# Mixer: order of work at the batch boundaries and in the drain

**Profile.** The page is one execution under the profiler, slowest core; times in us unless marked ns, Lnnn a source line. Parts: engine busy times, 40 slices in busy tenths (PEclk is TensorE's granted clock), DMA queues, the critical chain, the costliest instruction groups (busy, mean ns, idle before and its releaser), DMA issues. The chain is left out here.

```text
span 1573.2 us, 20487 instructions
## 1 busy us (share of the span) xinstructions
PE 1472.1 (94%) x6816; PEld 1019.0 (65%) x6816; DVE 1055.5 (67%) x2012; ACT 782.1 (50%) x1679; POOL 481.6 (31%) x522
## 2 busy tenths in 40 slices
PE   5799999999999999889999997899999969999998
PEld 3455545555555555268888885677777748888886
DVE  6778888888888887235454546678787854545444
ACT  2668887888877878412122124555555521221210
POOL 0566667666663321100110104323232320101010
PEclk9789999999999999999999998999999989999999
DMA  8877776676666440070000002000000014000000
GB/s 264 114 136 115 116 127 102 108 135 109 109 109 112 62 61 1 27 306 23 1 1 0 1 1 67 14 1 1 1 1 1 1 46 201 28 1 27 1 27 27
DMA packets 64407, 101.70 MB, mean 65 GB/s; under 512 B 5524, under 2 KB 26780, under 8 KB 64304
## 3 DMA queue, kind: packets, MB, share of 16 engines
q1 hardware_dynamic: 64304, 100.40, 31.0%
HBM read 48.59 MB, written 13.63 MB: 40 GB/s over the span
## 5 line engine op out<-in xcount | busy, mean ns | idle before, releaser
L1140 PE MATMUL bank<-ffn_nH,ffn_wf 128*128 128x512 f32 x768 | 301.4, 392 | 13.4 <-DMA ffn_wf<-ffn_q 13.4
L1140 PE MATMUL bank<-ffn_nL,ffn_wf 128*128 128x512 f32 x768 | 300.7, 392 | 0.0
L1199 ACT ACTIVATE ffn_h<-bank,col 128x512 f32<-128x512 f32 x96 | 66.2, 690 | 408.7 <-PE bank L1140 408.7
L1230 DVE SCALAR_TENSOR_TENSOR ffn_h<-bank,col,ffn_h 128x512 f32<-128x512 f32 x96 | 72.0, 750 | 272.6 <-PE bank L1140 272.6
L715 ACT ACTIVATE att_PT<-bank,coef 128x512 f32<-128x512 f32 x256 | 174.7, 684 | 68.2 <-PE bank L476 67.1
L1087 POOL TENSOR_TENSOR X<-X,ffn_N 128x512 f32<-128x512 f32 x28 | 35.4, 1293 | 558.7 <-DVE ffn_N L1220 558.7
L910 DVE SCALAR_TENSOR_TENSOR att_E<-bank,att_nmax,att_E 128x512 f32<-128x512 f32 x256 | 189.5, 740 | 4.5 <-ACT att_E L673 4.0
L673 ACT ACTIVATE att_E<-bank,att_nmax 128x512 f32<-128x512 f32 x256 | 175.3, 685 | 7.4 <-DVE att_nmax L798 7.2
L460 PE MATMUL bank<-att_Ds,att_Qs 96*128 96x512 f32 x256 | 170.9, 668 | 7.0 <-DVE att_Ab L905 3.4
L798 DVE TENSOR_REDUCE att_nmax<-bank 128x1 f32<-128x512 f32 x256 | 174.1, 681 | 2.2 <-PE bank L448 1.5
L1140 PEld LDWEIGHTS bank<-ffn_nH,ffn_wf 128*128 128x128 f32 x768 | 145.5, 190 | 44.4 <-DMA ffn_wf<-ffn_q 14.0
(11 more groups left out here) (165 smaller groups left out, 2893.8 us busy)
## 6 DMA issues: line engine op xcount, KB each, us to landing
ffn_wf<-ffn_q SPq DMA_DIRECT2D x24, 768.0 KB, 11.9
att_Ks<-att_tmp SPq DMA_DIRECT2D x48, 256.0 KB, 5.8
att_Qs<-att_tmp SPq DMA_DIRECT2D x48, 256.0 KB, 10.2
att_Ds<-att_tmp SPq DMA_DIRECT2D x48, 256.0 KB, 5.8
ffn_q<-wreg SPq DMA_DIRECT2D x36, 256.0 KB, 10.7
X<-x SPq DMA_DIRECT2D x8, 1024.0 KB, 5.5
out<-X SPq DMA_DIRECT2D x16, 256.0 KB, 2.0
wreg<-w_gate SPq DMA_DIRECT2D x12, 256.0 KB, 3.0
```

Of the source, the lines that this page charges most:

```text
L1140: mm = pe.matmul(bank[2 * j + i % 2][:, :], w[:, k, :], part[:, k, :], start=(k == 0 and part is ph["nH"]), stop=(k == KT - 1 and part is ...
```

**Old kernel.**

| quantity | before |
|---|---|
| median of 3 runs | 1574.76 us (1570.96 to 1575.75) |
| profiled execution | 1575.31 us, span of the core 1573.2 us |
| PE busy | 1472.1 us, 94% |
| DVE busy | 1055.5 us, 67% |
| ACT busy | 782.1 us, 50% |
| POOL busy | 481.6 us, 31% |
| mean granted TensorE clock | 0.973 |

**Task.**

```python
def mixer(hidden_states, in_proj_w, gate_proj_w, out_proj_w, conv_w, conv_b, dt_w, dt_b, A_log, Bp, Cp, Dp):
    proj = hidden_states @ in_proj_w.T                     # 512 -> 1024
    gate = jax.nn.sigmoid(hidden_states @ gate_proj_w.T)
    xp = jnp.pad(proj, ((0, 0), (DCONV - 1, 0), (0, 0)))
    conv = conv_b
    for k in range(DCONV):                                 # 4 taps
        conv = conv + xp[:, k:k + L, :] * conv_w[:, k]
    X = jax.nn.silu(conv).reshape(B, L, NHEADS, HEADDIM)
    dt = jax.nn.softplus(jnp.einsum('blhp,hp->blh', X, dt_w) + dt_b)
    decay = jnp.exp(dt[..., None] * -jnp.exp(A_log))
    drive = dt[..., None] * Bp * X
    states = scan(s = decay * s + drive)                   # over the 512 positions
    y = Cp * states + Dp * X
    return (y.reshape(B, L, INNER) * gate) @ out_proj_w.T

x = x + attention(layernorm(x))
x = x + ffn(layernorm(x))
x = x + mixer(layernorm(x), ...)
x = x + ffn(layernorm(x))
```

**Patch.** Three groups of edits, all in the mixer but for one argument of a helper.

- Boundary: all four token tiles are turned in one row in the last step of a batch, between the halves of an output projection (which comes out split by token tiles), and their high and low parts are made two by two around the end of that step; the SiLU of the batch's last tile, the product with the gate, and the output projection are put at other places of the order. Input projections of tiles 1 and 3 go to a free output bank.
- Halves: the high part of the time step is made right after the softplus and the layer norm's scalars, which no longer ask for a table of their own; the low part is a function of its own.
- Drain: it is written out. The last four tiles of output weights are split into the token buffers, which are free by then; the low parts of the last five products are made on VectorE instead of GpSimd, each after the next tile's drive; two spreads stand ahead of an output projection; the turn still stands ahead of the last output projection.

```diff
-        def layernorm_scalar(act, ph, n=0):
-
-            act.preload_act_table_set("natural_log_exp_and_others")
+        def layernorm_scalar(act, ph, n=0, load=True):
+
+            if load:
+                act.preload_act_table_set("natural_log_exp_and_others")
...
+
+                def in_bank(p):
+
+                    return bank[OUT if p in (1, 3) else IN]
+
+                DRAIN = NT - HALF
+
+                def out_part(part, o):
+
+                    if o >= DRAIN:
+                        return ph["n" + part][:, o - DRAIN, :]
+                    return ph["o" + part][:, o % 2, :]
+
+                def product_ready(eng, q):
+
+                    if q < DRAIN - 1:
+                        eng.wait_ge(ph["cb_low"], q + 1)
+                    else:
+                        eng.wait_ge(ph["cb_last"], q - DRAIN + 2)
 
...
-                    def project_out(o):
+                    def project_out(o, ts=range(TT)):
                         b, j = divmod(o, MT)
-                        pe.wait_ge(ph["cb_low"], o + 1)
+                        product_ready(pe, o)
                         pe.wait_ge(ph["o_low"], o + 1)
-                        for t in range(TT):
+                        if o == 0:
+                            pe.wait_ge(ph["convd"], 4)
+                        for t in ts:
                             if j == 0 and b >= 1:
                                 pe.wait_ge(ph["x_out"], TT * (b - 1) + t + 1)
-                            for x, w in (("cbH", "oH"), ("cbH", "oL"), ("cbL", "oH")):
+                            for x, w in (("cbH", "H"), ("cbH", "L"), ("cbL", "H")):
                                 mm = pe.matmul(bank[OUT + t][:, :], ph[x][:, o % NCB, t * P:(t + 1) * P],
-                                               ph[w][:, o % 2, :], start=(j == 0 and (x, w) == ("cbH", "oH")),
+                                               out_part(w, o), start=(j == 0 and (x, w) == ("cbH", "H")),
                                                stop=(j == MT - 1 and x == "cbL"))
                             if j == MT - 1:
                                 mm.then_inc(ph["out_end"], 1)
-                        if j < MT - 1:
+                        if j < MT - 1 and t == TT - 1:
                             mm.then_inc(ph["out_mm"], 1)
...
-                    def project_both(p, q=None, h=None):
-                        if p % MT and p:
+                    def project_both(p, between=()):
+                        if p % MT and p >= 5:
                             pe.wait_ge(ph["convd"], p)
-                        elif p:
+                        elif 2 <= p < 5:
+                            pe.wait_ge(ph["convd"], p - 1)
+                        elif p >= MT:
                             pe.wait_ge(ph["n_low"], KT * (p // MT + 1) - 1)
-                        project(p, 0, bank[IN], ph["in_mm"])
-                        if q is not None:
-                            spread(q)
-                        if h is not None:
-                            time_steps(h)
+                        project(p, 0, in_bank(p), ph["in_mm"])
+                        for f, i in between:
+                            f(i)
...
                     for s, p, q, o in steps():
                         h = half_of(s)
-                        if p is not None and p and p % MT == 0:
-                            b = p // MT
+                        if p is None:
+                            break
+                        if p and p % MT == 0:
                             spread(q)
                             time_steps(h)
+                            project_both(p)
+                        else:
+                            between = [(spread, q)] if q is not None else []
+                            project_both(p, between + ([(time_steps, h)] if h is not None else []))
+                        if p % MT == MT - 1 and p + 1 < NT:
+                            b = s // MT + 1
+                            project_out(o, (0, 1))
+                            turn(b, 0)
+                            turn(b, 1)
+                            project_out(o, (2, 3))
                             turn(b, 2)
                             turn(b, 3)
-                            if o is not None:
-                                project_out(o)
-                            project_both(p)
-                            continue
-                        if p is not None:
-                            project_both(p, q, h)
-                        else:
-                            if q is not None:
-                                spread(q)
-                            if h is not None:
-                                time_steps(h)
-                        if o == NT - 1:
-                            pe.wait_ge(ph["drive"], NT)
-                            pe.wait_ge(ph["decay"], NT)
-                            pe.wait_ge(ph["convd"], NT)
-                            pe.wait_ge(ph["gated"], NT)
-                            pe.wait_ge(ph["normed"], TT * BATCH)
-                            layernorm_turn(pe, ph, 0)
-                        following = s // MT + 1 if p is not None and p % MT == MT - 1 else BATCH
-                        if following < BATCH:
-                            turn(following, 0)
-                        if o is not None:
+                        elif o is not None:
                             project_out(o)
-                        if following < BATCH:
-                            turn(following, 1)
+
+                    spread(DRAIN - 1)
+                    time_steps(NH - 1)
+                    project_out(DRAIN - 2)
+                    spread(DRAIN)
+                    spread(DRAIN + 1)
+                    project_out(DRAIN - 1)
+                    spread(DRAIN + 2)
+                    project_out(DRAIN)
+                    spread(DRAIN + 3)
+                    project_out(DRAIN + 1)
+                    project_out(DRAIN + 2)
+                    pe.wait_ge(ph["drive"], NT)
+                    pe.wait_ge(ph["decay"], NT)
+                    pe.wait_ge(ph["convd"], NT)
+                    pe.wait_ge(ph["gated"], NT)
+                    pe.wait_ge(ph["normed"], TT * BATCH)
+                    layernorm_turn(pe, ph, 0)
+                    project_out(DRAIN + 3)
 
...
                     def out_high(o):
-                        if o >= 2:
+                        if o >= DRAIN:
+                            act.wait_ge(ph["gate_mm"], NT)
+                        elif o >= 2:
                             drained(act, o - 2)
-                        act.activation(ph["oH"][:, o % 2, :], mix_out[:, o % MT, :], ACT.Copy).then_inc(ph["o_high"], 1)
+                        act.activation(out_part("H", o), mix_out[:, o % MT, :], ACT.Copy).then_inc(ph["o_high"], 1)
...
-                        act.preload_act_table_set("natural_log_exp_and_others")
+                        if h < NH - 1:
+                            act.preload_act_table_set("natural_log_exp_and_others")
...
                     for s, p, q, o in steps():
                         h = half_of(s)
-                        if p is not None and p and p % MT == 0:
-                            tokens_high(p // MT)
-                        if p is not None and p and p % MT == 0 and q is not None:
+                        if p is None:
+                            break
+                        if p and p % MT == 0:
                             decay(q)
                             softplus(h)
+                            product_high(q - 1)
+                            out_high(q)
+                            first_tap(p)
                             time_high(h)
-                        if p is not None:
+                        else:
                             first_tap(p)
-                        if p is None or p % MT or p == 0:
                             if q is not None:
                                 decay(q)
                             if h is not None:
                                 softplus(h)
-                        if h is not None and h % 2 == 0:
-                            layernorm_scalar(act, ph, h // 2)
-                        if p is not None and p + 2 < MT:
+                                layernorm_scalar(act, ph, h // 2, load=False)
+                                time_high(h)
+                        if p + 2 < MT:
                             split_high(p + 2)
-                        if p is not None:
-                            act.wait_ge(ph["gate_mm"], p + 1)
-                            if p >= RING:
-                                act.wait_ge(ph["comb"], p - RING + 1)
-                            act.activation(ph["gate"][:, p % RING, :], bank[GATE][:, :], ACT.Tanh, scale=0.5)\
-                                .then_inc(ph["gated"], 1)
-                            act.wait_ge(ph["convd"], p + 1)
-                            if p >= 1:
-                                act.wait_ge(ph["act_x"], p)
```

(146 more changed lines are left out.)

**After the run.** The kernel now needs 1.1% less time.

| quantity | before | after |
|---|---|---|
| median | 1575.26 us (4 runs, 1570.96 to 1578.22) | 1557.8 us (4 runs, 1555.84 to 1560.94) |
| ratio after / before | | 0.9894, 95% interval 0.9878 to 0.9909 |
| profiled execution, span | 1575.31 us, 1573.2 us | 1556.06 us, 1554.2 us |

What follows compares the result with a forecast made beforehand. The prediction took TensorE to bound the mixer's steady steps, with only its waiting to win: 8 us from the halves, 2 from taps and boundaries, 7 from the drain, 17 us in sum, giving 1558 us, between 1550 and 1567.

Steps and rivals of the forecast that it cites:

- the time steps: Halves: TensorE's spread waits 9.3 us for the time step's low part; high part first wins 8 us back.
- the convolution taps and the boundaries: Boundaries and first steps: TensorE's waits for taps, 4.9 us in seven, shrink; net gain 2 us.
- the drain: Last tiles: decay made ahead shortens each tile's loop, and the last softplus comes earlier; 7 us of 38 won.
- The forecast's new wait: Boundaries: a wait for the product, made later now, partly replaces the waits for the taps; net gain 2 us.
- an earlier last softplus: Drain: the last softplus comes earlier and wins 1.5 us of the drain's 7.
- 1.4 for each of four tiles: Drain: a tile takes an estimated 4.4 us instead of 5.85, 5.6 us over four tiles.
- the loop would become VectorE's own work: Drain: with decay made ahead, drive to gate product takes 4.06 us plus a low part of 0.7.
- The way to the other side: Mixer steps: loaded VectorE finishes last, late product holds up output projections and next batch; 1580 us, slower given 0.03.
- The clock: Drain: TensorE's clock, 0.87 before, may stay low and take back a little of the gain.

**Why the prediction was right in sum, and where its terms missed.**

The forecast was 1558 us, 17 less than before: 8 us from the time steps, 2 from the convolution taps and the boundaries, 7 from the drain. Measured were 1557.8 us, 17.5 less by the medians, and 18.1 less in the mixer of the profiled executions, in these three parts about 9.5, 4.7 and 4.0. That TensorE's waits would go and its work stay was right, and so was which of the three is the largest. That the sum came out to within 1 us is luck: two terms were too small, one was too large, and the errors cancelled.

**The main cause: the high part of the time step is made before the tanh functions.** Every four tiles TensorE's spread, which copies the time step over the channels, waited for the low part of the time step, 9.3 us in four waits; the forecast said that 8 of them would go. The stretches of the mixer that hold these waits became 3.5 us (first batch) and 6.0 us (later batches) shorter, 9.5 in all, and with this edit alone in the kernel before they became 9.5 us shorter too. The kernel before ran on ScalarE, around a middle half (start, us):

```profile
1065.49 0.63 ACT L1484 ACTIVATE mix_el<-mix_el 128x512 f32<-128x512 f32 x1
1066.14 1.28 ACT L156 ACT_TABLE_LOAD   x1
1067.44 0.30 ACT L158 ACTIVATE ln_v<-mv,eps 128x4 f32<-128x4 f32 x1
...
1067.99 1.28 ACT L1543 ACT_TABLE_LOAD   x1
...
1070.82 0.62 ACT L1490 ACTIVATE mix_dtH<-mix_el 128x512 fp32r<-128x512 f32 x1
```

and the kernel after:

```profile
1056.59 0.64 ACT L1516 ACTIVATE mix_el<-mix_el 128x512 f32<-128x512 f32 x1
1057.13 0.28 ACT L159 ACTIVATE ln_v<-mv,eps 128x4 f32<-128x4 f32 x1
...
1059.69 0.63 ACT L1522 ACTIVATE mix_dtH<-mix_el 128x512 fp32r<-128x512 f32 x1 [2.04 <-DVE mix_el L1671]
1060.34 1.28 ACT L1576 ACT_TABLE_LOAD   x1
```

From the end of the softplus to the end of the high part it is now 3.1 us instead of 5.3, and ScalarE even waits 2.04 of them for VectorE; two table loads and three operations (two tanh and a product's high part) more stood in between before. One of the loads is left out, the rest is order. The two were not run apart, but in this half the 2.04 us of waiting are longer than the load's 1.28, so that by these rows the new order alone would have done here; in the first batch the same wait is 0.39 us, and there the load that is left out can count too.

Alone, this edit took 6.4 us off the mixer of the profiled execution, and 3.9 off the medians of the kernel (1571.6 us beside 1575.5; by the interval of the ratio, 3.3 to 7.6): TensorE then met VectorE's taps at the boundaries and in the drain, and 3.1 us were given back. The whole change keeps them. For the drain this is shown: in the kernel after with the old drain put back, the drain took 41.5 us instead of 36.7. For the boundary's new order it follows by difference only, as no kernel had it alone.

**Taps and boundaries: forecast 2 us, measured 4.7.** This term was too small. Most of what it left out is the first batch. Its first four tiles took 27.0 us, of which the trace showed only 2.0 us as waits for the taps, in four waits of 0.5; with a second bank for tiles 1 and 3, alone in the kernel before, they took 24.0. A tile then takes 5.44 us, its 24 matmuls at 0.23 us apart, instead of 6.24, so a wait shown as 0.5 us cost 0.8. How that can be is seen at a restart of TensorE, here in the drain of the kernel after:

```profile
1261.67 0.39 PE L1402 MATMUL bank<-mix_nL,mix_cbH 128*128 128x512 f32 x1
...
1261.90 0.39 PE L1402 MATMUL bank<-mix_nH,mix_cbL 128*128 128x512 f32 x1
...
1262.58 0.50 PE L1402 MATMUL bank<-mix_nH,mix_cbH 128*128 128x512 f32 x1 [0.29 <-DVE mix_cbL L1691]
1262.91 0.39 PE L1402 MATMUL bank<-mix_nL,mix_cbH 128*128 128x512 f32 x1
```

In a stream the matmuls start 0.23 us apart (1261.67, 1261.90) though each is shown for 0.39, with an end that the profile models, so a wait counted from the end of the last one leaves out 0.16; and after the wait the second one starts 0.33 later instead of 0.23. Together that is 0.26 us beside the wait of 0.29.

The other 1.6 us come from the three boundaries, 68.3 to 66.7. The forecast counted only the waits for the taps, 1.0 us at each boundary; in the kernel before, the turn of the tokens waited there too, 2.3 us in five waits, and these are gone. Against the kernel with the earlier time step alone, 70.5, the boundaries are 3.8 us shorter. The forecast's new wait, for the product that is made later, did not come at any boundary. What stands there is the old wait for the taps, a little longer, 1.2 us each time instead of 1.0. That wait has more than one reason. In the kernel before it was there with an unstretched skip and gate product:

```profile
1104.37 0.75 DVE L1590 SCALAR_TENSOR_TENSOR mix_st<-wreg,skip,mix_st 128x512 f32<-128x512 f32 x1
1105.16 0.69 DVE L1594 SCALAR_TENSOR_TENSOR mix_st<-wreg,mix_st 128x512 f32<-128x512 f32 x1
...
1110.25 0.50 PE L1342 MATMUL bank<-mix_nH,mix_wH 128*128 128x512 f32 x1 [0.98 <-DVE wreg L1605]
```

In the kernel after TensorE comes earlier, and GpSimd works beside VectorE. From its timeline, at a boundary:

```profile
1093.06 1.30 POOL L1778 TENSOR_TENSOR mix_cbL<-mix_st,mix_cbH 128x512 fp32r<-128x512 f32 x1 [9.33 <-ACT mix_cbH L1545]
1093.16 1.75 DVE L1645 SCALAR_TENSOR_TENSOR mix_st<-wreg,skip,mix_st 128x512 f32<-128x512 f32 x1
...
1094.32 1.75 POOL L1767 TENSOR_TENSOR mix_oL<-wreg,mix_oH 128x512 fp32r<-128x512 f32 x1
...
1094.94 1.67 DVE L1652 SCALAR_TENSOR_TENSOR mix_st<-wreg,mix_st 128x512 f32<-128x512 f32 x1
...
1098.89 0.50 PE L1362 MATMUL bank<-mix_nH,mix_wH 128*128 128x512 f32 x1 [1.22 <-DVE wreg L1663]
```

The skip and the gate product take 1.75 and 1.67 us instead of 0.75 and 0.69, 2 us more in all, just ahead of the taps, and TensorE's 1.22 us of waiting stand behind them. That a quiet GpSimd would remove this wait at a boundary was not tried, and is not shown.

**The drain: forecast 7 us, measured 4.0.** The drain is what is left after the last projections: spreads, scans and output projections of the last tiles. This step failed in size, in both of its parts. The forecast was 1.5 us from an earlier last softplus and 1.4 for each of four tiles, 5.6. That the loop would become VectorE's own work, with the decay made ahead, was right: VectorE's idle time of 1.79 us a tile is gone.

- The head won 0.2 us, not 1.5 (14.2 to 14.0, from the last input projection to the drive of tile 28). The softplus did come earlier: the high part of the time step was ready 9.5 us after the last input projection instead of 11.0. But on VectorE a skip and a gate product now stand between it and the low part, and the low part is stretched to 1.77 us beside a GpSimd subtraction, so that it was ready at 12.5 instead of 12.2 us. TensorE's queue is no earlier either: the product of tile 26 is combined later, behind the SiLU; its low part on GpSimd takes 2.08 us, and the output projection that waits for it 3.31 us stands ahead of the next spread in TensorE's queue, at a low clock for 8 of its 12 matmuls. With tile 26's low part moved to VectorE the head was 14.3 us; with GpSimd's last four subtractions of weights cut to one column it was 15.1, as that output projection ran at the lower clock throughout; with both 13.5.
- The tiles won 3.7 us, not 5.6 (26.4 to 22.7). This is the kernel after:

```profile
1241.68 0.80 PE L1402 MATMUL bank<-mix_oH,mix_cbH 128*128 128x512 f32 x1 [3.31 <-POOL mix_cbL L1778]
...
1244.06 1.77 DVE L1676 TENSOR_TENSOR mix_dtL<-mix_el,mix_dtH 128x512 fp32r<-128x512 f32 x1
...
1247.46 0.75 DVE L1625 SCALAR_TENSOR_TENSOR mix_st<-bank,bc,wreg 128x512 f32<-128x512 f32 x1 [1.02 <-ACT mix_dec L1529]
...
1248.60 5.30 POOL L1767 TENSOR_TENSOR mix_nL<-wreg,mix_nH 128x512 fp32r<-128x512 f32 x3 [3.32 <-ACT mix_nH L1500]
1249.51 1.60 DVE L1645 SCALAR_TENSOR_TENSOR mix_st<-wreg,skip,mix_st 128x512 f32<-128x512 f32 x1
1251.14 1.63 DVE L1652 SCALAR_TENSOR_TENSOR mix_st<-wreg,mix_st 128x512 f32<-128x512 f32 x1
1252.69 0.74 DVE L1625 SCALAR_TENSOR_TENSOR mix_st<-bank,bc,wreg 128x512 f32<-128x512 f32 x1
...
1254.50 0.50 PE L1402 MATMUL bank<-mix_nH,mix_cbH 128*128 128x512 f32 x1 [4.15 <-DVE mix_cbL L1691]
...
1257.01 0.74 DVE L1625 SCALAR_TENSOR_TENSOR mix_st<-bank,bc,wreg 128x512 f32<-128x512 f32 x1
```

From drive to drive, tile 28 takes 5.23 us and tile 29 4.32, and 4.04 follow for tile 30 (its successor's drive starts at 1261.05); before they took 5.37, 5.79 and 5.85. The forecast's own rows gave 4.06 + 0.7 = 4.76 us a tile, and it took 4.4 without a row for the difference; the 4.06 hold a scan of 1.77 us that takes 1.22 where GpSimd is idle. So 4.4 was a little too much for tiles 29 and 30, and it was wrong for tile 28: the three subtractions of output weights that the change puts in a row on GpSimd, 5.30 us, lie on tile 28 and stretch its skip and gate product from 0.75 and 0.69 us to 1.60 and 1.63. With these subtractions cut to one column this stretch took 20.6 and 20.7 us in the two kernels that had the cut, 2.0 to 2.1 less, with tile 28 at 3.45 and 3.44 us. That 3.7 + 2.1 = 5.8 is near the forecast's 5.6 is again a cancelling of errors: only three tiles have a successor whose drive can come earlier, and from tile 31's drive to the end it was 9.4 us before and 9.1 after. There TensorE's own queue, the turn for the FFN and the last output projections, sets the end; after 1262.58 it does not wait.

The Trainium skill, "SBUF — State Buffer", section "SBUF: two separate sides", says that GpSimd and VectorE share a port pair as an exclusive lock, and that a VectorE operation with two SBUF inputs competes for it with a GpSimd operation that reads SBUF. This case's traces agree: the skip and gate product, with both inputs in SBUF, go from 0.75 and 0.69 us to 1.60 and 1.63, and the drive, with one input in PSUM, keeps 0.74 while GpSimd works. They also look like a lock rather than a shared width: at the boundary above the skip ends 0.55 us after the GpSimd operation that it met (1094.91 and 1094.36), and the gate product 0.54 after the next one (1096.61 and 1096.07).

**The way to the other side** that the forecast named, 1580 us, was that VectorE, loaded with more, would end last in each step, and that the late product would hold up output projections and through them the next batch. VectorE did come late, but only at the three boundaries, where TensorE waited 1.2 us for the taps each time, and in the drain, by 2.1 us. It did not cost the whole gain, the middles of the batches, 6.0 us shorter, never felt it, and no output projection at a boundary waited for a product.

**The clock** was said to stay low in the drain and take back a little. Its mean was 0.88 and 0.92 in the two stretches after, 0.89 and 0.87 before. With GpSimd's last subtractions cut to one column it was 0.50 throughout the output projection of tile 26, which stood behind a wait of 3.3 us, and the head of the drain was 1.1 us longer. How much of the 4.0 us the clock moved in either direction in other executions stays open.

**What to carry to other kernels.**

Before moving work to hide a wait, look at what stands between the producer and the operation that it feeds in the queue of the same engine; here a copy of 0.6 us had two table loads and five operations ahead of it, and putting it first, with one of the loads left out, was worth more than all else, 9.5 of 18.1 us. A wait taken from the bottleneck engine brings it to the next meeting point earlier, and part of the gain stays there unless that point is mended too: alone, 9.5 us became 6.4. When low-part subtractions are spread over GpSimd and VectorE, count each GpSimd operation as time of VectorE's two-input operations as well, and do not put several in a row next to VectorE's critical loop.

**What the runs showed of the hardware that was not expected.**

- Asking for a table that is already loaded costs as much as a new one. In the kernel before, ScalarE ran Exp and Ln from the softplus's table, and the helper's request for the same table right behind them took 1.28 us; without the request the following Ln ran at once (the activations at L158 and L160 of before have no load ahead of them in the kernel after). The Trainium skill, "ScalarE: Activation LUTs", section "What ACT_TABLE_LOAD costs", gives about 1283 ns for the load; the trace agrees with 1.28 us. The same section adds about 1380 ns of drain to every switch to a different set. Here the measurement differs: the softplus's load, from tanh's table, runs from 1053.81 to 1055.09, ScalarE's operation ahead of it ends at 1053.80 and the next starts at 1055.11, so the whole pause is 1.3 us.
- A short wait of TensorE costs more than it shows, by 0.26 us at the restart that was read and by 0.3 in the first batch; four waits shown as 0.5 us stood for 3.0 us.
- One GpSimd subtraction over 128x512 made a VectorE operation with two SBUF inputs up to 1.1 us longer: 0.85 to 1.1 in the rows above, 0.5 in one where GpSimd was nearly done (1.25 us instead of 0.75). It was itself delayed, from 1.3 to 1.77 us and, on one product, from 1.27 to 2.08 us.
